# Four of seven stages of a two-layer model kernel: written-out turns against loops on the engines

## The diff under test

In the feed-forward, front, route and experts, the Python `for` over turns becomes `Fori` on ScalarE, TensorE, VectorE and GpSimd. The turn number is then a register of the engine, the body is in the program once, and the values waited for and a few offsets are worked out from the register. The first and last turns that differ stay outside. Attention and scan aren't touched.

```diff
 # feed-forward
-            for pair in range(0, CHUNKS // 2):
+            with pool.Fori(0, CHUNKS // 2) as pair:
...
-            for pair in range(0, CHUNKS // 2 - 1):
+            with act.Fori(0, CHUNKS // 2 - 1) as pair:      # the same for pe and dve
                 turn(pair)
             turn(CHUNKS // 2 - 1, last=True)
 # front
-            for b in range(0, B - 1):
+            with pool.Fori(0, B - 1) as b:
                 turn(b)
             turn(B - 1, last=True)
...
             turn(0, first=True)
-            for b in range(1, B):
+            with act.Fori(1, B) as b:                       # the same for pe and dve
                 turn(b)
 # route
-            for b in range(0, B - 1):
+            with pool.Fori(0, B - 1) as b:
                 for h in range(HALVES):
                     split(b, h)
...
-            for b in range(1, B - 1):
+            with act.Fori(1, B - 1) as b:
                 turn(b)
...
-            for b in range(1, B):
+            with pe.Fori(1, B) as b:                        # the same for dve
                 turn(b)
 # experts
-            for q in range(0, PAIRS // TURN):
+            with act.Fori(0, PAIRS // TURN) as q:           # the same for pe
...
-            for q in range(1, PAIRS // TURN - 1):
+            with pool.Fori(1, PAIRS // TURN - 1) as q:
                 turn(q)
...
-            for q in range(1, PAIRS // TURN):
+            with dve.Fori(1, PAIRS // TURN) as q:
                 turn(q)
```

More of the change, by code:

```diff
@@ L778, in _ @@
             pe.wait_ge(quantized, 4)
-            for pair in range(0, CHUNKS // 2 - 1):
+            with pe.Fori(0, CHUNKS // 2 - 1) as pair:
                 turn(pair)
@@ L851, in _ @@
             quantize(2)
-            for pair in range(0, CHUNKS // 2 - 1):
+            with dve.Fori(0, CHUNKS // 2 - 1) as pair:
                 turn(pair)
@@ L1268, in _ @@
             turn(0, first=True)
-            for b in range(1, B):
+            with dve.Fori(1, B) as b:
                 turn(b)
@@ L1872, in _ @@
             turn(0, first=True)
-            for b in range(1, B):
+            with pe.Fori(1, B) as b:
                 turn(b)
@@ L2111, in _ @@
             pe.transpose(row_b[:], sel[:].rearrange("e g c -> e (g c)"), ident[0:EXPERTS, 0:EXPERTS]).then_inc(rows_turned, 1)
-            for q in range(0, PAIRS // TURN):
+            with pe.Fori(0, PAIRS // TURN) as q:
                 def turn(s):
```

## What the kernel has to compute

```python
x = _layernorm(x + attention(x))            # x: 4 x 1024 x 512, 16 heads, RoPE, causal
x = _layernorm(x + ffn(x))                  # (sigmoid(x @ q(w1).T) * (x @ q(w2).T)) @ q(w3).T, hidden 1408
x = _layernorm(x + selective_scan_block(x)) # in_proj, 4-tap conv, SiLU, x_proj, dt_proj, softplus, scan, gate, out_proj
x = _layernorm(x + moe(x))                  # 64 experts, top 8, at most 64 tokens kept of each, hidden 192
```

## The kernel as it stood

| | |
|---|---|
| median of 3 runs | 4675.94 us (4671.53 to 4683.64) |
| the profiled execution's own time | 4679.54 us |
| its span | 4677.8 us, 57925 instructions |
| TensorE busy | 3975.8 us (85%) |
| VectorE, ScalarE, GpSimd busy | 2854.9, 2252.7, 2062.2 us |
| granted TensorE clock | 0.932 |

### Its profile

The page is one execution under the profiler, slowest core; times in us unless marked ns, Lnnn a source line. Parts: engine busy times, 40 slices in busy tenths (PEclk is TensorE's granted clock), DMA queues, the critical chain, the costliest instruction groups (busy, mean ns, idle before and its releaser), DMA issues. The chain is left out here.

```text
span 4677.8 us, 57925 instructions
## 1 busy us (share of the span) xinstructions
PE 3975.8 (85%) x21463; PEld 2576.9 (55%) x21463; DVE 2854.9 (61%) x4125; ACT 2252.7 (48%) x4040; POOL 2062.2 (44%) x1028
## 2 busy tenths in 40 slices
PE   8999999999968999799999189999999996994661
PEld 4444444444427777665666077777777775781220
DVE  2553563554533222246878699999999997583115
ACT  1332332333332222234454299999999997331110
POOL 4330331321101221102222399999999997431230
PEclk8999999999979999899999599999999998996885
DMA  3122211221130101122222322312231212556997
GB/s 117 46 55 64 73 35 57 73 66 41 40 121 25 37 18 37 58 99 89 102 87 93 109 101 73 109 52 94 73 109 48 98 37 74 195 196 215 290 292 238
DMA packets 186774, 448.57 MB, mean 96 GB/s; under 512 B 18209, under 2 KB 19873, under 8 KB 185985
## 3 DMA queue, kind: packets, MB, share of 16 engines
q1 hardware_dynamic: 164016, 376.33, 24.2%
q0 software_dynamic: 18256, 60.19, 4.5%
q10 hardware_dynamic: 4224, 8.39, 0.5%
HBM read 266.31 MB, written 127.94 MB: 84 GB/s over the span
## 5 line engine op out<-in xcount | busy, mean ns | idle before, releaser
L1417 POOL TENSOR_TENSOR sc_hb<-sc_w,sc_b_all 128x2048 f32<-128x2048 f32 x256 | 1157.5, 4556 | 34.0 <-DMA sc_b_all<-bc_d 17.0
L1451 ACT ACTIVATE sc_decay<-sc_dt,sc_a_neg 128x512 f32<-128x512 f32 x1024 | 826.3, 807 | 38.0 <-DVE sc_hb L1556 33.7
L1441 ACT ACTIVATE sc_h_T<-sc_turn,sc_c_col 128x512 f32<-128x512 f32 x1024 | 816.6, 798 | 2.6 <-PE sc_turn L1489 2.0
L1489 PE MATMUL sc_turn<-sc_ident,sc_hb 128*128 128x128 f32 x4096 | 660.0, 284 | 119.0 <-ACT sc_h_T L1441 54.9
L1489 PEld LDWEIGHTS sc_turn<-sc_ident,sc_hb 128*128 128x128 f32 x4096 | 442.0, 141 | 346.8 <-ACT sc_h_T L1441 220.1
L1556 DVE TENSOR_TENSOR_SCAN sc_hb<-sc_decay,sc_hb 128x512 f32<-128x512 f32 x512 | 603.0, 1217 | 12.7 <-POOL sc_hb L1417 6.2
L1556 DVE TENSOR_TENSOR_SCAN sc_hb<-sc_decay,sc_state,sc_hb 128x512 f32<-128x512 f32 x512 | 609.0, 1265 | 0.4 <-issue 0.3
L1495 PE MATMUL sc_y_acc<-sc_ident,sc_h_T 128*128 128x128 f32 x4096 | 598.6, 273 | 0.0
L343 ACT ACTIVATE at_probs<-at_sc_T 128x512 f32<-128x512 f32 (+3 forms) x768 | 328.2, 501 | 349.7 <-PE at_sc_T L431 291.7
L1495 PEld LDWEIGHTS sc_y_acc<-sc_ident,sc_h_T 128*128 128x128 f32 x4096 | 478.4, 141 | 0.1
L518 DVE TENSOR_REDUCE at_part_max<-at_misc 128x1 f32<-128x512 f32 (+3 forms) x512 | 277.4, 585 | 129.0 <-PE at_misc L401 80.0
(11 more groups left out here) (257 smaller groups left out, 6987.2 us busy)
## 6 DMA issues: line engine op xcount, KB each, us to landing
ex_w<-in_w SPq DMA_DIRECT2D x32, 1536.0 KB, 11.3
sc_b_all<-bc_d SPq DMA_DIRECT2D x32, 1024.0 KB, 12.3
ex_w<-in_w SPq DMA_DIRECT2D x32, 768.0 KB, 15.0
at_q_st<-at_high SPq DMA_DIRECT2D x128, 128.0 KB, 3.4
sz_d<-fr_sz SPq DMA_DIRECT2D x64, 256.0 KB, 2.0
xs_d<-fr_xs SPq DMA_DIRECT2D x64, 256.0 KB, 2.0
dt_d<-fr_soft SPq DMA_DIRECT2D x64, 256.0 KB, 2.1
sc_dt<-dt_d SPq DMA_DIRECT2D x16, 1024.0 KB, 5.1
```

The lines of the kernel that those rows point to most:

```text
L1417: pool.tensor_tensor(hb[:, n % STATE_SLOTS], w[:, i % 2], b_all[:, i // 2, n].unsqueeze(1).broadcast_to([P, GROUP, CHUNK]), ALU.mult)\
L1441: act.activation(h_T[:, (n * BLOCKS + k) % TURN_SLOTS], turn_b[k % 2][:], ACT.Copy, scale=c_col[:, i // 2, k, n:n + 1]).then_inc(h_T_done, 1)
L1451: act.activation(decay[c % 2][:], dt[:, i % 2, c], ACT.Exp, scale=a_neg[:, i % 2 * GROUP + c, n:n + 1]).then_inc(decay_done, 1)
L1489: last = pe.transpose(turn_b[k % 2][:, c], hb[:, n % STATE_SLOTS, c, k * P:(k + 1) * P], ident[:])
```

## On the chip

New time over old: 0.9984, so close to no change.

The kernel after took 4663.66 us (median of 19 runs, 4656.26 to 4677.69); the kernel before, on the same chips, 4668.90 us (19 runs, 4660.90 to 4683.64). The ratio is 0.9984, with a 95% interval of 0.9976 to 0.9991: faster by 4 to 11 us. The profiled execution after took 4656.26 us, with a span of 4654.7 us.

The account below looks back on a forecast made before the run. It took feed-forward and front as bound by TensorE, experts by a chain of indirect transfers. From 4675.9 us it added 21 for half-hidden jumps and 4 for register work: about 4700 us, range 4668 to 4755.

Parts of the forecast that it names:

- What bounds the stages: Changed stages: feed-forward and front bound by TensorE, experts by a chain of indirect transfers with waits for gathers and scatters.
- The price of a jump: Feed-forward, front, route, experts: about 15 jumps back at 2.8 us each, 42 us if all exposed, half hidden.
- The register work: Each looping engine works out semaphore wait values in registers, mostly while it would have waited anyway: 4 us.
- The code that is no longer fetched: Whole program: instruction queues moved 3.7 MB of 449 MB, so removing repeated code saves at most a fraction of a per cent of traffic.
- the strongest against it: Experts: loop bodies at hand need no fetches, each of 32 pairs 1 us shorter, kernel 4645 us; over 0.3% faster: 0.10.

Follow-up runs that it names:

- shorter program: Kernel before without attention, feed-forward and scan, expert stage run four times: 2494.57 us written out, 2445.32 us with all four stages as loops.

## Looking back

### Why the prediction was wrong

The prediction was 4700 us, some 24 us slower, from 15 jumps at 2.8 us each with half hidden (21 us) and 4 us of register work. Measured was 4663.66 against 4668.90 us, 0.16% faster (ratio 0.9976 to 0.9991). Of the 36 us between forecast and outcome, 7 lie in the starting point, 4675.94 us from three runs of the kernel before; the rest is the price of the change, 24 us forecast where 5 were gained. The gain comes from the experts' stage, which is 13 to 15 us shorter in the traces as loops.

**What bounds the stages** was read right. In the feed-forward TensorE waits 18.4 us in six waits before and after. In the experts a chain of gathers and scatters sets the pace, before and after: there GpSimd's scatters waited 70.5 us for the scatter ahead and 69.5 for the product to be scattered, and after the change 126.7 and 9.2.

**The price of a jump is the step that failed.** It was put together from a plain transfer's 2.0 us to landing and 0.8 us for a block of code, as if every jump fetched its target. In the trace, TensorE took 0.21 to 0.23 us at a taken jump and went on 0.06 us later, and its weight loads hardly paused. On the other engines the next instruction came 0.1 to 0.3 us after. Just one loop, VectorE's in the front, had to fetch: 3.3 and 2.8 us, with a block of code moving in each gap, and both times VectorE had 5 us to wait for ScalarE, so 0.4 and 0.3 us of it showed. The jumps were 12 or 13 an engine, not 15. With loops in the feed-forward, front and route alone the kernel took 4673.6 us against 4671.5, a ratio of 0.9995 to 1.0013, where the predicted price asked for 1.002 to 1.003.

The Trainium skill, "Runtime: NRT & Kernel Launch", section "Instruction fetch mechanics", states that a taken branch whose target isn't in the current window of two blocks of 256 instructions has to fetch it before execution can continue. The trace agrees in part: the one body that stalled was the longest off TensorE, 339 records, but ScalarE's of 313 didn't, and TensorE's bodies of up to 1154 records, longer than two blocks, jumped without a stall.

**The register work** was put at 4 us. 2117 more instructions run, and all that can be seen, together with the jumps, is 2.3 to 2.5 us more in the route; the feed-forward was 0.6 us longer as loops, but also in a trace in which it was written out.

**The code that is no longer fetched** was dismissed as a fraction of a per cent of the traffic. As traffic it is: 0.5 MB of 449. But its term was put at nothing, and the experts' loops, which the forecast gave no gain, are the main cause of the measured one: the experts' stage took 342 and 341 us as loops against 355 and 356 written out, in four traces, with 1 block of TensorE's code moved in it against 8. There gathers and scatters follow each other in one chain while the DMA engines are nine tenths busy. With four such stages in a shorter program, loops took 2445.3 us and written-out code 2494.6, 12.3 us a stage. TensorE's loop alone gave 38.9 of these 49.2 us; it is the engine with the most code, 28 blocks of 16 KB fewer. Adding 0.3 MB of fetched code on SyncE alone made the shorter program 23.7 us longer, with ranges that overlap, though its weight loads started no later; in that trace two successive scatters were on average 10.0 us apart near a fetched block and 7.7 elsewhere, a difference of 2.3 us where 0.8 would come at random. So that the experts' loops are the gain, and TensorE's most of it, is shown; that it comes by the fetches is the reading that fits all runs best, but it isn't proved. The saved DMA time (28 us for TensorE) is less than the saved kernel time (39), so either a block delays the chain by more than its own length, or something else helps too; TensorE's matmuls, busy 9.2 us less at a slightly higher clock, are a candidate for a part.

The prediction did name this way as the strongest against it, with 1 us a pair in the experts, and gave a gain of over 0.3% a chance of 0.10. It was 0.4 us a pair (12.3 us over 32 pairs), and the outcome, 0.16% faster, fell among the times within 0.3%, at 0.30.

The sum by measured terms: experts -12 to -15, route +2.4, feed-forward 0 to +1, front 0, in all -9 to -13 us. The measured ratio gives -4 to -11, and the medians -5. In the whole kernel the experts' loops alone moved the median by 6.5 us (ratio 0.9981 to 1.0001), so the single traces may show more of the gain than there is.

### What to carry to other kernels

Written-out turns aren't free and loops on the engines needn't cost: where an engine's body stayed at hand, a jump was 0.1 to 0.3 us here, and the register work was done while the engine would have waited. If the reading by fetches is right, the place to look for a gain is a stage where small dependent transfers share nearly full DMA engines with streamed code; the engine with the most instructions gave most of it here. A change in who waits for whom isn't yet a cause: here it came with one set of loops and most of the saved time with another. Before pricing a jump, find one in a trace; and look for a wait just behind the jump, as here it covered even a stall of 3 us.

### What the runs showed of the hardware

In the experts' loop ScalarE loads its function tables again in every turn; the loops of the other three stages added no such load. Two instructions of ScalarE in the experts after (durations ns min/median/max, first and last start):

```profile
L2046 ACT ACT_TABLE_LOAD  x8: 1283/1283/1283, 4263.6 to 4523.8; - x8
...
L2049 ACT ACT_TABLE_LOAD  x8: 1283/1283/1283, 4265.5 to 4525.7; - x8
```

Written out, the stage has one table load; as a loop it has 16, two in each turn of four pairs. The 15 more are 19.2 us of ScalarE, all of its rise from 2252.7 to 2272.1 us, and the stage is nevertheless shorter. In a stage bound by ScalarE these 19.2 us could outweigh the gain.

Blocks of code differ by queue: 16 KB and about 1.0 us each for TensorE, 8 KB and about 0.4 us for the others.
